# Row sums of four heads at once in an attention kernel: 32-column tiles, their spread, and the order of the products

## The diff under test

The row sums of a step's four heads are made at once, each in a column tile of 32 (bank_d rows 0, 64, 32 and 96 on), in place of two heads at 64 columns twice a step. psum grows to four parts and lies in the buffer that held the inverse, the raw and the finished output; its last two parts serve for the inverse as well. ScalarE inverts and VectorE makes the Newton step once a step. ScalarE then copies bank_d to both halves of the inverse, and VectorE moves in 32 rows at a time what belongs elsewhere, so that each head's inverse stands on 64 rows; then it multiplies the two halves of the raw output, in place. In VectorE's order one half's spread and product stands ahead of the unit's maxima and the other behind it. The negated maxima move to rows 96 on of k1. The sums of queries and keys, the output product and the held value products take other units, and the last output product takes its pairs in another order.

```diff
@@ -698,9 +698,10 @@
     OT = PAIRS // 2
     UNITS = TT * G // 2
     AHEAD = 5
+    MAX_ROW = 96
     Wqh, Wql, Wkh, Wkl, Wvh, Wvl = kept.Wqh, kept.Wql, kept.Wkh, kept.Wkl, kept.Wvh, kept.Wvl
     Woh, Wol = sb("Woh", [P, PAIRS, D], F32R), sb("Wol", [P, PAIRS, D], F32R)
-    cos, sin, ident, ones = kept.cos, kept.sin, kept.ident, sb("ones", [P, HD])
+    cos, sin, ident, ones = kept.cos, kept.sin, kept.ident, sb("ones", [P, 32])
     xT, xt_in, acc = kept.xT, kept.xt_in, kept.acc
 
     straight, swapped, qs, ks = kept.straight, kept.swapped, kept.qs, kept.ks
...
@@ -709,11 +710,13 @@
     vs, v = sb("vs", [P, TT, KV * HD]), sb("v", [P, KV, TT, HD])
     kswapped = vs[:].rearrange("p (n t) d -> p n (t d)", n=2)
     mx = sb("mx", [P, 2, P])
-    nmh, nml = sb("nmh", [P, P], F32R), sb("nml", [P, P], F32R)
+    nmh, nml = k1[MAX_ROW:P, 0, 0:P], k1[MAX_ROW:P, 1, 0:P]
     p = sb("p", [P, TT, 2, L])
-    psum = sb("psum", [P, 2, L])
-    outs = kept.outs
-    rden, o_raw, o = outs[:, 0], outs[:, 1], outs[:, 2:4]
+    psum = kept.outs
+    inverse, o = psum[:, 2:4], sb("o", [P, 3, L])
+    rden = inverse[:, 0]
+    TILE = (0, 64, 32, 96)
+    MOVED = (((0, 32), (64, 96)), ((32, 0), (96, 64)))
     oh, ol = sb("oh", [P, OT, L], F32R), sb("ol", [P, OT, L], F32R)
 
     bank_m, bank_s = ps("bank_m", [P, 2, L]), ps("bank_s", [P, 2, L])
...
@@ -773,23 +777,23 @@
 
         return not (is_last(b) and g >= 2)
 
-    HELD = ((2, 3, 6, 7), (1, 2, 4, 5), (2, 3, 6, 7), (1, 2, 5))
+    HELD = ((2, 3, 7), (1, 2, 4, 5), (2, 3, 7), (1, 2, 5))
 
     def holds_values(b, g, u):
 
         if u not in HELD[g]:
             return False
-        if isinstance(b, int) and b == 0 and (g, u) in ((0, 6), (0, 7)):
+        if isinstance(b, int) and b == 0 and (g, u) == (0, 7):
             return False
-        return not is_last(b) or (g, u) in ((0, 2), (0, 3), (0, 6), (0, 7), (1, 1), (2, 6), (2, 7), (3, 1))
-
-    def odd_sums(g):
+        return not is_last(b) or (g, u) in ((0, 2), (0, 3), (0, 7), (1, 1), (1, 2), (2, 7), (3, 1), (3, 2))
+
+    def sums_unit(g):
 
         return 1 if g % 2 == 0 else 0
 
-    def even_sums(g):
-
-        return 5 if g % 2 == 0 else 6
+    def raw_slot(g, half):
+
+        return 2 if half else g % 2
 
     stage, w_in = kept.stage, kept.w_in
 
...
@@ -945,22 +949,28 @@
             pool.tensor_tensor(ks[:, 2 + n], ks[:, 2 + n].bitcast(F32), ks[:, n].bitcast(F32),
                                ALU.subtract).then_inc(k_lo, 1)
 
-        def output_lo(r, half, slot):
+        def output_lo(r, raw, slot):
             pool.wait_ge(oh_done, r + 1)
-            pool.tensor_tensor(ol[:, slot], o[:, half], oh[:, slot].bitcast(F32), ALU.subtract).then_inc(ol_done, 1)
+            pool.tensor_tensor(ol[:, slot], o[:, raw], oh[:, slot].bitcast(F32), ALU.subtract).then_inc(ol_done, 1)
 
         def add_weights(s, u):
 
             n, kt, r = UNITS * s + u, u % TT, 2 * s + u // TT
+            sums = psum[:, 0:2] if u < TT else psum[:, 2:4]
             if kt == 1:
                 pool.wait_ge(exp_done, n + 1)
-                if past(r, 1):
-                    pool.wait_ge(den_mm, r)
-                pool.tensor_tensor(psum[:], p[:, 0], p[:, 1], ALU.add).then_inc(psum_done, 1)
+                if isinstance(s, int) and s == 0 and u == 1:
+                    pool.wait_ge(w_lo, 1)
+                if past(s, 1):
+                    if u < TT:
+                        pool.wait_ge(den_mm, s)
+                    else:
+                        pool.wait_ge(o_done, 2 * s)
+                pool.tensor_tensor(sums, p[:, 0], p[:, 1], ALU.add).then_inc(psum_done, 1)
             elif kt > 1:
                 pool.wait_ge(exp_done, n + 1)
                 pool.wait_ge(psum_done, 3 * r + kt - 1)
-                pool.tensor_tensor(psum[:], psum[:], p[:, kt], ALU.add).then_inc(psum_done, 1)
+                pool.tensor_tensor(sums, sums, p[:, kt], ALU.add).then_inc(psum_done, 1)
 
         pool.wait_ge(w_hi, 1)
         pool.tensor_tensor(flat(Wol), stage, flat(Woh).bitcast(F32), ALU.subtract).then_inc(w_lo, 1)
...
@@ -972,22 +982,22 @@
                 s = 4 * b + g
                 for u in range(UNITS):
                     if u == 5 and (past(b, 1) or g > 0):
-                        output_lo(2 * s - 1, 1, (2 * g - 1) % OT)
+                        output_lo(2 * s - 2, raw_slot(g - 1, 1), (2 * g - 1) % OT)
+                    if u == 6 and (past(b, 1) or g > 0):
+                        output_lo(2 * s - 1, raw_slot(g - 1, 0), (2 * g - 2) % OT)
                     add_weights(s, u)
                     if u == 2 and rotates(b, g):
                         lo_queries(s + 2, g % 2, 0)
-                    if u == 3 and (past(b, 1) or g > 0):
-                        output_lo(2 * s - 2, 0, (2 * g - 2) % OT)
                     if u == 3 and g == 2 and not is_last(b):
                         lo_keys(b + 1, 0)
                     if u == 4 and rotates(b, g):
                         lo_queries(s + 2, g % 2, 1)
-                    if u == 0 and g == 3 and not is_last(b):
+                    if u == 1 and g == 3 and not is_last(b):
                         lo_keys(b + 1, 1)
 
         batches(pool, body)
-        output_lo(2 * STEPS - 2, 0, OT - 2)
-        output_lo(2 * STEPS - 1, 1, OT - 1)
+        output_lo(2 * STEPS - 2, raw_slot(KV - 1, 1), OT - 1)
+        output_lo(2 * STEPS - 1, raw_slot(KV - 1, 0), OT - 2)
 
     @block.scalar
     def _(act):
...
@@ -1016,31 +1026,35 @@
                            (bank_f[half] if bank is None else bank)[:],
                            ACT.Copy).then_inc(v_done, 1)
 
-        def output_raw(r):
-
-            act.wait_ge(pv_mm, TT * (r + 1))
-            if past(r, 1):
-                act.wait_ge(o_done, r)
-            else:
-                act.wait_ge(w_lo, 1)
-            act.activation(o_raw[:], bank_o[:], ACT.Copy).then_inc(raw_done, 1)
-
-        def invert(r):
-
-            act.wait_ge(den_mm, r + 1)
-            if past(r, 1):
-                act.wait_ge(newton_done, r)
-            act.activation(rden[:], bank_d[:], ACT.Ln).then_inc(ln_done, 1)
-            act.wait_ge(ln_done, r + 1)
-            act.activation(rden[:], rden[:], ACT.Exp, scale=-1.0).then_inc(rden_done, 1)
-
-        def output_hi(r, half, slot, b, g):
+        def output_raw(s, g, half):
+
+            act.wait_ge(pv_mm, TT * (2 * s + half + 1))
+            if half and past(s, 1):
+                act.wait_ge(ol_done, 2 * s - 1)
+            if not half and past(s, 2):
+                act.wait_ge(ol_done, 2 * s - 2)
+            act.activation(o[:, raw_slot(g, half)], bank_o[:], ACT.Copy).then_inc(raw_done, 1)
+
+        def invert(s):
+
+            act.wait_ge(den_mm, s + 1)
+            act.activation(rden, bank_d[:], ACT.Ln).then_inc(ln_done, 1)
+            act.wait_ge(ln_done, s + 1)
+            act.activation(rden, rden, ACT.Exp, scale=-1.0).then_inc(rden_done, 1)
+
+        def place_inverse(s):
+
+            act.wait_ge(newton_done, s + 1)
+            for half in range(2):
+                act.activation(inverse[:, half], bank_d[:], ACT.Copy).then_inc(placed_done, 1)
+
+        def output_hi(r, raw, slot, b, g):
             act.wait_ge(o_done, r + 1)
             if g >= 2:
                 act.wait_ge(wo_mm, 2 * TT * b + TT)
             elif past(b, 1):
                 act.wait_ge(wo_mm, 2 * TT * b)
-            act.activation(oh[:, slot], o[:, half], ACT.Copy).then_inc(oh_done, 1)
+            act.activation(oh[:, slot], o[:, raw], ACT.Copy).then_inc(oh_done, 1)
 
         act.wait_ge(kept.keyrows_in, 16)
         for g in range(1, KV):
...
@@ -1067,33 +1081,33 @@
                         act.wait_ge(psum_done, 3 * (r - 1) + max(kt, 1))
                     act.activation(p[:, kt], bank_s[:], ACT.Exp).then_inc(exp_done, 1)
                     if u == 0 and (past(b, 1) or g > 0):
-                        output_raw(2 * s - 1)
+                        output_raw(s - 1, g - 1, 1)
+                    if u == 1 and (past(b, 1) or g > 0):
+                        invert(s - 1)
+                    if u == 2 and (past(b, 1) or g > 0):
+                        place_inverse(s - 1)
                     if u == 1 and g == 2 and not is_last(b):
                         keys_hi(b + 1, 0)
                     if u == (2 if g == 2 else 1) and rotates(b, g):
                         queries_hi(s + 2, b + (g + 2) // KV, (g + 2) % KV, 0)
-                    if u == 2 and (past(b, 1) or g > 0):
-                        invert(2 * s - 1)
-                    if u == (3 if g == 2 else 2) and (past(b, 1) or g > 0):
-                        output_hi(2 * s - 2, 0, (2 * g - 2) % OT, *before)
                     if u == 3 and rotates(b, g):
                         queries_hi(s + 2, b + (g + 2) // KV, (g + 2) % KV, 1)
-                    if u == 4 and (past(b, 1) or g > 0):
-                        output_hi(2 * s - 1, 1, (2 * g - 1) % OT, *before)
```

(191 more changed lines are left out.)

## The program it belongs to

```python
b, l, _ = x.shape
q = (x @ Wq).reshape(b, l, H, HD).transpose(0, 2, 1, 3)      # 16 heads of 64
k = (x @ Wk).reshape(b, l, KV, HD).transpose(0, 2, 1, 3)     # 4 key heads, each used by 4 heads
v = (x @ Wv).reshape(b, l, KV, HD).transpose(0, 2, 1, 3)
...
q = q * cos + _rotate_half(q) * sin
k = k * cos + _rotate_half(k) * sin
attn = jnp.einsum('bhqd,bhkd->bhqk', q, k) / math.sqrt(HD)
...
attn = attn + slopes[None, :, None, None] * rel[None, None, :, :]
attn = jax.nn.softmax(attn, axis=-1)
out = jnp.einsum('bhqk,bhkd->bhqd', attn, v)
out = out.transpose(0, 2, 1, 3).reshape(b, l, H * HD)
return out @ Wo
```

## Baseline

| | |
|---|---|
| time, median of 3 runs | 1141.45 us (1138.98 to 1149.08) |
| the profiled execution's own time | 1139.13 us |
| its span in the profile | 1137.3 us |
| busy, share of the span | TensorE 95%, its weight loads 63%, VectorE 73%, GpSimd 65%, ScalarE 49% |
| from 180 to 1100 us (920 us) | TensorE 898.20 us, VectorE 662.36, GpSimd 629.30, ScalarE 449.32; granted clock 0.99 |
| chain that ended last | TensorE 76%, of it the row sums (L1363) 5% and the value products (L1352) 20% |
| VectorE's maxima (L1146) | 251 of 1220 ns |
| GpSimd idle before its first addition of a half (L959) | 247.4 us, most of it (130.2) until the row sums L1363 |

### Profiler output for the unedited kernel

One profiled execution on the slowest core, in us unless ns is written; L12 is line 12 of the kernel. 1 busy time (PEld: TensorE's weight loads), 2 busy tenths in 40 slices (PEclk: granted clock), 3 DMA queues, 4 the chain that ended last, 5 costly groups with the idle time before them and its releaser, 6 DMA issues.

```text
span 1137.3 us, 17896 instructions
## 1 busy us (share of the span) xinstructions
PE 1080.0 (95%) x5456; PEld 713.6 (63%) x5456; DVE 831.6 (73%) x1249; ACT 557.9 (49%) x816; POOL 744.8 (65%) x405
## 2 busy tenths in 40 slices
PE   3889997899999999999999999999999999999997
PEld 3889996555656565656565656565656565566553
DVE  7999987578676867777677767777677768766641
ACT  4745545245454545454545454445444545454553
POOL 3566636367766776677667766776667666867764
PEclk8999998799999999999999999999999999999998
DMA  5533235654454545554455445543654274526400
GB/s 199 186 112 106 99 110 153 145 132 103 93 139 113 117 99 107 144 116 89 101 147 118 97 95 136 121 108 80 149 127 102 66 166 110 122 44 147 99 2 19
DMA packets 86427, 128.37 MB, mean 113 GB/s; under 512 B 27498, under 2 KB 45420, under 8 KB 85872
## 3 DMA queue, kind: packets, MB, share of 16 engines
q1 hardware_dynamic: 86384, 127.85, 46.0%
HBM read 22.43 MB, written 16.78 MB: 34 GB/s over the span
## 4 chain that ended last, share of the span: by engine, by line
PE 76%; DVE 4%; issue 2%; SPq 1%; POOL 1%; DMA 1%; ACT 0%; DVEq 0%; POOLq 0%
PE a_bank_o L1352 20%; PE a_bank_s L1338 12%; PE a_bank_m L1313 10%; PE a_bank_s L1339 10%; PE a_bank_f L92 8%; PE a_bank_f L1276 8%; PE a_bank_d L1363 5%; PE a_bank_f L1264 2%; DVE kept_work L1123 1%; DVE kept_work L1138 1%; DVE a_mx L1146 1%; POOL a_psum L963 0%; DMA a_q<-kept_qs 0%; SPq L100 0%; PE a_bank_m L1286 0%
## 5 line engine op out<-in xcount | busy, mean ns | idle before, releaser
L1146 DVE TENSOR_REDUCE a_mx<-a_bank_m 128x2 f32<-128x1024 f32 x251 | 306.3, 1220 | 219.6 <-PE a_bank_m L1313 219.6
L1068 ACT ACTIVATE a_p<-a_bank_s 128x1024 f32<-128x1024 f32 x256 | 262.5, 1025 | 353.5 <-PE a_bank_s L1339 352.8
L963 POOL TENSOR_TENSOR a_psum<-a_psum,a_p 128x1024 f32<-128x1024 f32 x128 | 308.5, 2410 | 28.3 <-ACT a_p L1068 22.6
L959 POOL TENSOR_TENSOR a_psum<-a_p 128x1024 f32<-128x1024 f32 x64 | 157.1, 2455 | 247.4 <-PE a_bank_d L1363 130.2
L1352 PE MATMUL a_bank_o<-a_p,a_v 128*64 128x512 f32 x1024 | 251.0, 605 | 0.1
L1338 PE MATMUL a_bank_s<-a_q,a_k 68*128 68x512 f32 x512 | 218.6, 427 | 1.0 <-ACT a_p L1068 0.7
L1339 PE MATMUL a_bank_s<-a_q,a_k 128*128 128x512 f32 x512 | 203.6, 398 | 0.0
L1313 PE MATMUL a_bank_m<-a_k,a_q 66*128 66x512 f32 x502 | 164.8, 409 | 17.3 <-DVE a_mx L1146 15.8
L1338 PEld LDWEIGHTS a_bank_s<-a_q,a_k 68*128 68x128 f32 x512 | 97.0, 189 | 132.2 <-issue 83.5
L1352 PEld LDWEIGHTS a_bank_o<-a_p,a_v 128*64 128x64 f32 x1024 | 63.4, 136 | 119.7 <-issue 116.6
L1313 PEld LDWEIGHTS a_bank_m<-a_k,a_q 66*128 66x128 f32 x502 | 90.0, 191 | 49.3 <-DVE a_mx L1146 24.9
(11 more groups left out here) (194 smaller groups left out, 1657.9 us busy)
## 6 DMA issues: line engine op xcount, KB each, us to landing
a_q<-kept_qs SPq DMA_DIRECT2D x128, 256.0 KB, 4.4
kept_work<-kept_qs SPq DMA_DIRECT2D x128, 128.0 KB, 2.3
a_q<-kept_qs SPq DMA_DIRECT2D x128, 128.0 KB, 2.3
a_k<-kept_work SPq DMA_DIRECT2D x96, 128.0 KB, 3.9
kept_xT<-scratch_xt SPq DMA_DIRECT2D x8, 1024.0 KB, 5.2
kept_qs<-in_x SPq DMA_DIRECT2D x8, 512.0 KB, 4.0
scratch_xt<-kept_outs SPq DMA_DIRECT2D x8, 512.0 KB, 4.4
scratch_xt<-xTl SPq DMA_DIRECT2D x8, 512.0 KB, 4.8
```

The costliest lines, as they stand in the source:

```text
L959: pool.tensor_tensor(psum[:], p[:, 0], p[:, 1], ALU.add).then_inc(psum_done, 1)
L963: pool.tensor_tensor(psum[:], psum[:], p[:, kt], ALU.add).then_inc(psum_done, 1)
L1068: act.activation(p[:, kt], bank_s[:], ACT.Exp).then_inc(exp_done, 1)
L1146: dve.tensor_reduce(mx[:, parity, 2 * i:2 * i + 2], bank[:], axis=AX.X, op=ALU.max).then_inc(max_done, 1)
```

## Measured

Run time went up by 3.6%.

The changed kernel takes 1183.92 us (median of 4 runs, 1178.21 to 1185.32) where the kernel before, with one more run, takes 1141.20: a ratio of 1.0356, with a 95% interval from 1.0331 to 1.0381. It is slower by 3.6%. The forecast was 1122 us.

A forecast was written before the change was run, and what follows sets the result against it. TensorE was taken to bound the stretch (898 of 920 us); sums -29, tile shapes +6, stalls of the maxima +6, end -2 gave -19, thus 1122 us, range 1102 to 1146.

The forecast's parts named there:

- The gain on TensorE: Row sums of each step: four heads side by side take 0.91 us instead of 1.82, 29 us less over 32 steps.
- The rival that was named: Row sums: four tiles share one column stream, still 1.82 us; time about 1150 us; slower by over 1% given 0.19.
- The added work: VectorE in each step of some 29 us: four copies and slower SBUF products add 2 to 3 us.
- The step that failed: VectorE's added work mostly fits its idle time; 6 us in all allowed for stalls of the maxima.
- the clock: TensorE between 180 and 1100 us: granted clock read as 0.99; no term for a fall.
- The tile shapes: TensorE's 32-column sums beside 64-column value products, split once more: 0.2 us a step, 6 us added.
- The end: Last GpSimd additions begin some 7 us earlier, but two halves' copies and products follow: 2 us saved.

## Review

### Why the prediction was wrong

**Main cause.** VectorE's added work holds up the reductions of the row maxima, TensorE waits for them, and behind some of these waits its clock falls to half. With the four copies cut from 512 columns to one, the time fell from 1183.9 to 1148.6 us; with the two products cut as well, to 1130.0 us, 1.0% below the kernel before. Those two kinds of VectorE work therefore cost 54 us together, more than the 43 us by which the change is slower. The other way round, four such copies a step put into the kernel before took it from 1143.7 to 1190.0 us.

**The gain on TensorE was right.** The prediction took 0.91 us off each step, 29 us, if four sums run side by side as two did. They do, at the place read: 0.99 us for four heads against 0.91 us for two, a saving of 0.83 us a step or 27 us. The Trainium skill (TensorEngine Tiling (Array Packing), Overview, Theoretical Speedup) gives up to 2x for 64 columns and up to 4x for 32; this trace agrees, since twice the heads take nearly the same time. The rival that was named, four tiles on one stream of columns at 1.82 us, did not happen.

**The added work was sized right.** The prediction said 2 to 3 us more a step for VectorE. The traces give 2 x (0.69 + 0.70 + 0.69) = 4.2 us before, and 0.69 + 0.70 + 4 x 0.69 + 2 x 1.25 = 6.6 us after (the copies were taken at 0.6 us and the products at 1.5).

**The step that failed** is "Most fits its idle time; I allow 6 us of stalls of the maxima." VectorE was 73% busy over the span, but the maxima pass through a single bank: each unit's matmul waits for the reduction before it, so over any few units VectorE has to finish one reduction per unit with all else that is queued between. In units 2 to 5 it was busy for nearly 15 us on end. In six of the eight batches of the attention TensorE's idle time grew from 9.9 to 28.7 us, by 19 us, where 6 us were allowed for the whole. Idle time averaged over the span was taken for slack where the work falls. Spreading does not save it: four such copies a step put into the kernel before at two places instead of one still took it to 1182.6 us.

**A term was missing: the clock.** The prediction took the granted clock as staying at its upper level, 2.4 GHz. Before, its mean over those six batches was 1.00; after, some waits of about 1.5 us are followed by stretches at 0.50 (1.2 GHz), and the mean over 729 us is 0.97. That is some 0.03 x 729 = 22 us at full speed, by a rounded figure. TensorE's busy time gives a closer one: 700.7 us in the changed kernel, and 683.1 us with VectorE's work on both halves moved behind the maxima, the same instructions at a clock of 1.00, so some 18 us. So six batches came out 32.4 us longer: 18.9 us of waits, and 13.6 us of busy time, in which the clock's loss outweighs the shorter sums. What makes one wait cost the clock and another not stays open: the kernel before waits some 1.6 us once a batch and keeps 1.00.

**The tile shapes cost about what was allowed,** 0.2 us a step, but the kernel's gain was still less than the sums saved. With the copies and products cut to one column, six batches of 24 steps were 12.2 us shorter than before. Read from start to start, the sums saved 20.9 us there, 0.87 us a step; the value products, split into more groups, took 5.5 us more, 0.23 us a step, and the maxima's matmuls 2.5 us more. Going back on the new order of the value products does not help: with those of one more unit held over again, as in the kernel before, the changed kernel took 1205.7 us.

**The end** was put at 2 us saved; it is 3 us longer. From the end of the last exponential it took 21.7 us instead of 18.7: the last half's additions start 3.5 us ahead of the last exponential instead of 1.6, not some 7 us earlier, and two halves' copies and products follow the sums.

### What to carry to other kernels

An engine's idle share over a span is no allowance for new work on it: where a single buffer passes between two engines once per unit, count what the second engine must do in each few units, against the length of those units. A saving on the engine that bounds the kernel can be lost twice when it is bought with work on the engine it waits for: here TensorE waited 19 us more in six batches, and half-clock stretches behind some of these waits cost about as much again. Before moving a product from a PSUM operand to two SBUF operands, look at how such an operation already fares in the trace beside GpSimd.

### What the runs showed of the hardware

A copy of 32 rows by 512 columns out of PSUM takes VectorE 0.687 us, as long as an operation on all 128 rows (0.69 us): four of them cost as much as four full ones.

The product of the inverse and the raw output takes, with both operands in SBUF, 0.68 us at best and 1.57 us at the median, the one with an operand in PSUM always 0.69. GpSimd's timeline of the changed kernel shows what runs beside the long ones:

```profile
585.92 2.38 POOL L973 TENSOR_TENSOR kept_outs<-kept_outs,a_p 128x1024 f32<-128x1024 f32 x1
...
589.96 1.29 POOL L954 TENSOR_TENSOR a_ol<-a_o,a_oh 128x512 fp32r<-128x512 f32 x1
```

The product that starts at 587.28 ends at 588.86, some 0.6 us behind the end of the first row (588.30), and the one from 590.03 ends at 591.80, 0.55 us behind the end of the second (591.25). Between 255 and 1140 us 59 products have a row of their own: the 21 that start with no GpSimd operation under way all take 0.68 to 0.69 us, and the 30 that start with 0.84 to 1.23 us of one left end 0.54 to 0.56 us after it. In the kernel before, the product with an operand in PSUM takes 0.69 us although a GpSimd operation is under way at its start in all 59 such rows from 255 to 1090 us. With both products moved behind the maxima, the median was 0.684 us. The Trainium skill (SBUF — State Buffer, SBUF: two separate sides) calls the port pair that VectorE and GpSimd share "an exclusive lock, not a bandwidth split"; the trace agrees, as those 30 products end near their own length behind the end of GpSimd's operation.

Even cut to one column the product took 0.79 us in the mean between 240 and 1100 us, though 0.146 us at the least: what it costs there is mostly not columns.

```profile
L1191 DVE SCALAR_TENSOR_TENSOR a_o<-kept_outs,a_o 128x1 f32<-128x1 f32 x62 | 48.9, 789 | 0.8
```
